# The loading stage of a four-layer graph network: X's turns without idle matmuls between them, and another order on VectorE and GpSimd

## The edit

`keep_awake` multiplies with `ones` instead of `ident` and takes a width; TensorE begins once `ones` is set, with three calls of 256 columns and one of 128; the two pairs of calls between X's turns are gone. VectorE runs X's first degrees ahead of its first copy, X's first scaling ahead of the second degrees, and Y's first loop sums and degrees behind the copies of X's aggregate. GpSimd takes X's first root before it sets the diagonal.

```diff
--- before.py
+++ after.py
@@ -441,10 +441,11 @@
                 for piece in last:
                     piece()
 
-            def keep_awake(n):
+            def keep_awake(n, width=HN):
 
                 for _ in range(n):
-                    nc.tensor.matmul(b_lin[:, 0:HN], ident[:], ones[:, 0:1].to_broadcast([P, HN]), start=True, stop=True)
+                    nc.tensor.matmul(b_lin[:, 0:width], ones[:], ones[:, 0:1].to_broadcast([P, width]),
+                                     start=True, stop=True)
 
             def keep_warm(n, s):
 
@@ -508,14 +509,11 @@
                 for h in HALVES:
                     linear("l3", s, h, w3, True)
 
-            pe.wait_ge(consts_ready, 2)
+            pe.wait_ge(consts_ready, 1)
             keep_awake(3)
-            turn_adj(X, 0)
-            turn_adj(X, 1)
-            keep_awake(2)
-            turn_adj(X, 2)
-            keep_awake(2)
-            turn_adj(X, 3)
+            keep_awake(1, HN // 2)
+            for t in range(NT):
+                turn_adj(X, t)
             keep_awake(1)
             l0_agg(X, 0)
             l0_agg(X, 1)
@@ -1041,21 +1039,21 @@
 
             loop_sum(X, 0)
             loop_sum(X, 1)
+            degrees(X, 0)
             at_copy(X, 1)
-            degrees(X, 0)
             loop_sum(X, 2)
             loop_sum(X, 3)
             l0_scales(X, 0)
+            l0_scale(X, 0)
             degrees(X, 1)
-            l0_scale(X, 0)
             at_copy(X, 3)
             l0_scales(X, 1)
             l0_scale(X, 1)
+            l0_agg_copy(X, 0)
             loop_sum(Y, 0)
+            l0_agg_copy(X, 1)
             loop_sum(Y, 1)
-            l0_agg_copy(X, 0)
             degrees(Y, 0)
-            l0_agg_copy(X, 1)
             l0_res(X, 0)
             l0_moments(X, 0)
             l0_res(X, 1)
@@ -1236,8 +1234,8 @@
                 nc.gpsimd.tensor_tensor(hT_lo[s][:], hT[s][:], hT_hi[s][:].bitcast(F32), ALU.subtract)\
                     .then_inc(hT_lo_ready, 1)
 
+            root0(X, 0)
             loops_at(X, 0)
-            root0(X, 0)
             root0(X, 1)
             loops_at(X, 1)
             root0(Y, 0)
```

## What the kernel has to compute

```python
# layer 0
A_hat = A * (1.0 - eye) + eye
d = 1.0 / (EPS + jnp.sqrt(jnp.sum(A_hat, axis=2)))
norm = A_hat * d[:, :, None] * d[:, None, :]
agg = jnp.einsum('bnm,bmf->bnf', norm, x)
out = jax.nn.relu(jnp.einsum('bnf,fo->bno', agg, kernel))
# the chain of layers
x = _layernorm(x + L0(x, adj))      # above
x = _layernorm(x + L1(x, adj))      # four gated steps: (adj^T h W), then a GRU cell
x = _layernorm(x + L2(x, adj))      # attention over the neighbours
x = _layernorm(x + L3(x, adj))      # degree-normalised convolution
```

## Baseline

| | |
|---|---|
| time, median of 2 runs | 126.0 us (125.98 to 126.03) |
| the profiled execution | 126.48 us, span of its slowest core (core 3) 124.8 us |
| spans of the 8 cores | 122.7 to 124.8 us |
| busy: TensorE, VectorE, ScalarE, GpSimd | 92%, 72%, 56%, 44% of the span |
| chain that ended last, by engine | PE 72%, DVE 13%, issue 5%, DMA 4%, POOL 3% |
| granted TensorE clock, mean of a core | 0.985 to 0.996 |

### One profiled run, no edit

The page is one execution under the profiler, slowest core; times in us unless marked ns, Lnnn a source line. Parts: engine busy times, 40 slices in busy tenths (PEclk is TensorE's granted clock), DMA queues, the critical chain, the costliest instruction groups (busy, mean ns, idle before and its releaser), DMA issues.

```text
span 124.8 us, 1812 instructions; the slowest of 8 cores (122.7 to 124.8 us)
## 1 busy us (share of the span) xinstructions
PE 114.2 (92%) x556; PEld 91.3 (73%) x556; DVE 90.3 (72%) x276; ACT 69.6 (56%) x141; POOL 54.8 (44%) x76
## 2 busy tenths in 40 slices
PE   5899989999999999999999999999998689999920
PEld 4478978488857878788788888888866478798810
DVE  0135598636993697999967748487999869698881
ACT  4354956652586557566475545654429979412261
POOL 3032286996246457065938120400592622612250
PEclk9999999999999999999999999999999999999998
DMA  3899897000000000000000000000000000000013
GB/s 70 144 260 305 226 290 244 8 0 3 0 0 0 0 5 0 0 0 0 0 3 5 0 0 0 0 0 0 0 3 5 0 0 0 0 0 0 0 45 125
DMA packets 4041, 5.43 MB, mean 44 GB/s; under 512 B 960, under 2 KB 2368, under 8 KB 4032
## 3 DMA queue, kind: packets, MB, share of 16 engines
q1 hardware_dynamic: 4032, 5.33, 15.8%
HBM read 4.80 MB, written 0.52 MB: 43 GB/s over the span
## 4 chain that ended last, share of the span: by engine, by line
PE 72%; DVE 13%; issue 5%; DMA 4%; POOL 3%; POOLq 1%; ACT 0%; SPq 0%; DVEq 0%
PE b_u L385 6%; PE b_u L377 4%; PE b_u L376 4%; PE b_u L375 4%; DMA a_raw_x<-in_adj 4%; PE b_lin L447 3%; PE b_t L369 3%; PE b_r L376 3%; PE b_r L375 3%; PE b_r L377 3%; PE b_z L375 3%; PE b_z L377 3%; PE b_z L376 3%; DVE att_x L966 2%; PE b_agg L271 2%
## 5 line engine op out<-in xcount | busy, mean ns | idle before, releaser
L1190 POOL TENSOR_TENSOR rstd_x<-ve_x,exps 128x2 f32<-128x2 f32 x8 | 5.9, 743 | 14.6 <-DVE ve_x L761 8.7
L638 ACT ACTIVATE uT_hi<-b_u 128x512 fp32r<-128x512 f32 x8 | 4.8, 598 | 10.5 <-PE b_u L377 7.8
L1236 POOL TENSOR_TENSOR hT_lo_y<-hT_y,hT_hi_y 128x512 fp32r<-128x512 f32 x4 | 5.2, 1312 | 12.2 <-ACT hT_hi_y L606 8.8
L653 ACT ACTIVATE rg<-b_r,half_b 128x512 f32<-128x512 f32 x8 | 5.5, 690 | 7.8 <-PE b_r L377 7.8
L1190 POOL TENSOR_TENSOR rstd_y<-ve_y,exps 128x2 f32<-128x2 f32 x8 | 5.6, 702 | 9.2 <-DVE ve_y L761 3.2
L658 ACT ACTIVATE zg<-b_z,half_b 128x512 f32<-128x512 f32 x8 | 5.5, 688 | 5.8 <-PE b_z L377 5.8
L447 PE MATMUL b_lin<-ones,ident 128*128 128x256 f32 x16 | 7.2, 604 | 1.4 <-POOL exps L1147 1.4
L894 DVE SCALAR_TENSOR_TENSOR rg<-rg,hb 128x512 f32<-128x512 f32 x8 | 5.5, 694 | 3.0 <-ACT rg L653 3.0
L1228 POOL TENSOR_TENSOR wh_lo<-whht,wh_hi 128x384 fp32r<-128x384 f32 x4 | 4.2, 1054 | 7.1 <-ACT wh_hi L586 7.1
L1236 POOL TENSOR_TENSOR hT_lo_x<-hT_x,hT_hi_x 128x512 fp32r<-128x512 f32 x4 | 5.1, 1284 | 4.5 <-ACT hT_hi_x L606 4.5
L910 DVE SCALAR_TENSOR_TENSOR ng<-zg,ng 128x512 f32<-128x512 f32 x8 | 6.1, 761 | 1.0 <-ACT ng L663 0.6
(11 more groups left out here) (341 smaller groups left out, 381.9 us busy)
## 6 DMA issues: line engine op xcount, KB each, us to landing
a_raw_x<-in_adj SPq DMA_DIRECT2D x4, 256.0 KB, 5.7
a_raw_y<-in_adj SPq DMA_DIRECT2D x4, 256.0 KB, 8.2
wiht<-in_wiht SPq DMA_DIRECT2D x1, 576.0 KB, 11.1
whht<-in_whht SPq DMA_DIRECT2D x1, 576.0 KB, 12.0
x_x<-in_x SPq DMA_DIRECT2D x1, 256.0 KB, 7.3
x_y<-in_x SPq DMA_DIRECT2D x1, 256.0 KB, 10.1
w1t<-in_w1t SPq DMA_DIRECT2D x1, 256.0 KB, 10.2
out<-xo_x SPq DMA_DIRECT2D x2, 128.0 KB, 1.7
```

Of the source, the lines that this page charges most:

```text
L653: nc.scalar.activation(rg[:], b_r[:], ACT.Tanh, bias=half_b[:, layer, 0:1], scale=0.25)\
L1190: nc.gpsimd.tensor_tensor(rstd[s][:, ts], ve[s][:, ts], exps[:, NT:NT + HT], ALU.pow)\
L1236: nc.gpsimd.tensor_tensor(hT_lo[s][:], hT[s][:], hT_hi[s][:].bitcast(F32), ALU.subtract)\
```

## Expected

TensorE was taken to bound the kernel, with its clock at full speed nearly throughout. From 126.0 us, less 0.45 for the removed idle matmuls, plus 0.9 for a new wait, the forecast was 126.5 us, range 125.4 to 128.0.

## Measured

Slower: a run takes 1.4% more time than it did.

The changed kernel took 128.75 us (median of 11 runs, 127.6 to 130.12), the kernel before 126.5 us (median of 10, 125.74 to 127.88). The ratio is 1.0142, with a 95% interval of 1.0093 to 1.019; it is smaller than that of the two medians because it compares only the undisturbed (fast) runs, and the five slow executions of the changed kernel that it leaves out have low clocks too, on 12 of 40 cores under 0.98, so that part of the clock's cost may be left out with them. It stands for 0.0142 x 126.5 = 1.8 us.

What follows compares the result with a forecast made beforehand.

Steps and rivals of the forecast that it cites:

- The order: Y's degrees moved behind the second copy of X's aggregate: a new TensorE wait of about 0.9 us before X's turn.
- a slip of 1.3 us: Y's degrees go from 15.15 to about 16.4 us; GpSimd's two inverse deviations of X slip from 18.09 by the same.
- 0.4 us of slack: X's last normalisation ended at 20.46 us and TensorE turned it at 20.84; the slipped end was forecast at 21.8.
- The gain of 0.45 us: Without the second idle pair (1.03 us) before turn 3, aggregation starts earlier until X's scaled features limit it: 0.45 us credited.
- The clock: Top of the range, 128.0 us: without the first pair, core 5 idles some 0.9 us beyond its 1.89 before turn 2.
- The sum: Whole kernel: 126.0 - 0.45 + 0.9, about 126.5 us; chances 0.91 within 2%, 0.07 slower, 0.02 faster.

## Looking back

### Why the prediction was right in one part and wrong in the sum

**The cause of the slowdown.** The change made the kernel 1.0142 times as long (0.0142 x 126.5 = 1.8 us) by two things in it. The first and larger is VectorE's new order: Y's first degrees are computed behind both copies of X's aggregate, which holds up GpSimd and then TensorE by 0.95 us on every core (6.75 us instead of 5.79 from the start of X's linear transform to the first graph step). The second is TensorE's clock: without the pairs of idle matmuls the engine waited up to 2.61 us for a late tile (up to 2.34 before), and its granted clock was 0.50 for part of the stretch from the late turns to X's aggregation on five of the eight cores, and on none before. On the worst core the aggregation took 5.2 us instead of 3.5; about 1.35 us of it is the clock's. With both undone and the rest of the change kept, the ratio to before was 0.9998 (0.9965 to 1.0032), so these two parts of the change are the whole of it, within about a third of a per cent. How much each has of the 1.8 us is less firm than that both cost: the order alone and the missing pairs alone each made the kernel before slower, by 1.3 and 0.6 us in the mean span of a core.

**The order: right, in mechanism and size.** The forecast was a slip of 1.3 us for Y's degrees and X's inverse deviations, of which 0.4 us of slack would be taken off, 0.9 us left. Measured against the first copy of the aggregate, the slip is 1.2 us for both. The stretch grew by 0.95 us: by 0.75 between the start of Y's aggregation and X's turn (1.86 to 2.61 us), where the forecast had put its 0.9, and by 0.16 ahead of Y's aggregation, where TensorE now waits for GpSimd's scaled features of Y, a small wait that the forecast left out. With that order alone in the kernel before, the stretch was 6.73 to 6.76 us on all eight cores.

**The gain of 0.45 us: wrong.** This is the step that failed first. The forecast said that turn 3 comes earlier without the pair ahead of it, and that the aggregation then starts 0.45 us earlier, until it waits for X's scaled features. Turn 3 did come earlier, but the features left almost no room. These are VectorE and TensorE on core 5 of the kernel before:

```profile
10.37 0.48 DVE L822 TENSOR_SCALAR xs_x<-x_x,d_x 128x128 f32<-128x128 f32 x2
...
10.52 0.60 PE L447 MATMUL b_lin<-ones,ident 128*128 128x256 f32 x2
...
10.96 0.61 PE L341 MATMUL b_u<-at_x,xs_x 128*128 128x128 f32 x4
```

The scaled features were done at 10.37 + 0.48 = 10.85 us and the aggregation began at 10.96: features and idle matmuls ended together, and taking away the one left the other. With TensorE's part of the change alone, two late cores whose turns were still fast started the aggregation 1.37 and 1.52 us behind the loop sum of tile 3; the late cores 1, 5 and 7 before needed 1.52 to 1.59. X's reordering moved the features forward and gave it back further on. On core 4 of the changed kernel, whose clock stayed up, this is the timeline:

```profile
7.39 0.28 DVE L783 CUSTOM_DVE_ANT_0 picked<-a_raw_x,ident 128x128 f32<-128x128 f32 x1
...
8.64 0.68 PE L341 MATMUL b_u<-at_x,xs_x 128*128 128x128 f32 x4 [0.43 <-DVE xs_x L820]
...
9.60 1.03 PE L341 MATMUL b_t<-at_x,xs_x 128*128 128x256 f32 x4
...
10.19 0.48 DVE L820 TENSOR_SCALAR xs_x<-x_x,d_x 128x128 f32<-128x128 f32 x2
...
10.63 0.89 PE L341 MATMUL b_u<-at_x,xs_x 128*128 128x256 f32 x3
```

From the loop sum of tile 3 to the aggregation it takes 8.64 - 7.39 = 1.25 us (1.59 on core 5 before, 10.96 - 9.37), but the second half of the features starts only at 10.19, behind the moved degrees and the copy, and the last groups of the aggregation start only at 10.63. The linear transform starts at 12.46 us, 5.07 us behind that loop sum; before, the late cores 1, 5 and 7 needed 5.03 to 5.10. Core 7, the other core of the changed kernel whose later turns and aggregation all ran fast, needed 5.53. For the late core 0, full clock would have given 14.70 - 9.55 = 5.15 us, an estimate from the start of its second scaling (12.43) and the times from there in core 4's rows (0.44 and 1.83). With pairs and order put back but X's reordering kept, the late cores 1, 2, 5 and 7 needed 5.06 to 5.27. On a late core, which sets the time, the gain is zero.

**The clock: seen, but put at nothing in the sum.** This is the second step that failed, and the larger. The forecast named the clock as the top of its range, 128.0 us, and let the likeliest case go without it, because core 5 had idled for 1.89 us and kept its level. That top was the author's estimate: the profile of the kernel before shows no fall while loading, and so not what one costs. The changed kernel lost about 1.35 us to it on its worst core, an estimate from the rows above. In the profile of the changed kernel, five of eight cores were granted 0.50 while loading, four of them (0, 2, 5 and 6) behind a wait of 2.20 to 2.61 us for a tile. (Core 1 also ran slow turns, but from its first tile on: 0.69 us at 4.29, and the records L348 took 0.61 us at 10.73.) The length of the wait alone does not tell. Core 7 of the kernel before idled as long and kept its level:

```profile
8.90 0.44 PE L255 MATMUL b_xn<-ident,a_raw_x 128*128 128x128 f32 x2 [2.34 <-DMA a_raw_x<-in_adj]
```

It had the first pair of idle matmuls ahead of its wait. With the pairs in place and Y's order moved, one core of eight did fall, behind a wait of 2.05 us: the pairs make the fall rare (1 of 32 profiled cores with them, 13 of 24 without), not impossible. With TensorE's part alone the ratio was 1.01 (1.0064 to 1.0137), and 24 of 56 cores had a mean granted clock under 0.98; with only the pairs put back none of 24 had. In the changed kernel the next turn was slow at once on cores 5 and 6 (0.69 us instead of 0.44) behind waits of 2.31 and 2.20 us; on core 0, behind 2.27 us, turn 3 was still fast (0.44 us) and the granted clock was 0.50 from 10.8 to 14.1 us.

**The sum.** The forecast, 126.0 - 0.45 + 0.9, was a slowdown of 0.45 us; measured were 1.8. With the gain at zero it is 0.95 us, and the remainder of 1.8 - 0.95 = 0.85 us is put down to the clock by subtraction. Of the distance between 126.5 forecast and 128.75 measured, 0.5 us is not the change's: the kernel before, too, took 126.5 us in the later runs, not the 126.0 of the two that the forecast started from.

**What stays open.** The two costs don't add up by the ratios, and taking one away brought the ratio down in neither case (1.0167 with the pairs back, 1.0159 with Y's order back, both in 4 runs): the order alone gave 1.0166 (1.0074 to 1.0258) and TensorE's part alone 1.01, both together 1.0142. By the mean span of a core, over the kernel before, they gave 1.3 and 0.6 us alone and 1.4 together. The time is that of the slowest of eight cores, and which core gets its tiles late changes from run to run, but that this explains the shortfall was argued and not measured. The order alone was timed in 4 runs; its fixed 0.95 us is the firm number, and the rest of its ratio may be chance. In the mean span of a core the clock's part reads 0.02 us by one pair of kernels (124.7 in the changed one and with the pairs put back) and 0.6 us by another (with Y's order put back, 124.0 against 123.3 before; with both put back, 123.2 against 123.1). That the order is the larger cause goes by these means and by its 0.95 us on every core, not by the ratios. Why a core with a wait of 2.3 us falls and another does not is open.

### What to carry to other kernels

Before taking filler work out of a gap, find what ends last there: here the scaled features ended within 0.1 us of the idle matmuls, so their removal could free next to nothing, and without them the clock fell on more than half of the profiled cores. A small operation on an engine far from the bottleneck (0.16 us on VectorE) can lead a chain through another engine (2.8 us on GpSimd) that releases the bottleneck; of the 1.2 us by which it slipped here, 0.95 were paid at the far end. A mean clock of a core can hide a fall (core 2 of the changed kernel has a mean of 0.983 and was granted 0.50 from 9 to 12 us): look at the windows of the stretch in question. On several cores, look at every core's trace: the waits for tiles were 0.2 us on some and 2.6 on others, and the time goes by the worst.

### What the runs showed of the hardware that was not expected

- The clock fell after the work had resumed on one core and in the wait on another. On core 0 of the changed kernel TensorE idled from 7.3 to 9.57 us, did turn 3 and an idle call at the fast rate, and ran at the granted clock 0.50 from about 10.8 us to 14.1, while it was busy all the time from 10.88 on. On core 5 it fell within the wait: the window from 8.00 to 9.00 us reads 0.52, and the turn at 8.45 was slow (0.69 us).
- It also fell with little idling just ahead: on core 3 of the changed kernel turns 0 and 1 at 5.68 and 6.36 us were fast (0.44 us for two records) and turn 3 at 7.84 slow (0.69), with gaps under 0.2 us between them and a wait of 1.47 us ahead of turn 0.
- The granted clock in the records read 1.00 while the engine was not yet fast. On core 3 of the kernel before it reads 1.00 from 4 to 10 us, while the four records of 256 columns of the idle pair at 6.94 us take 1.71 / 4 = 0.43 us each in the chain, against 0.22 us at 11.7. The durations of equal shapes are the safer sign there.
